# A graph layer on one core: loads that span 128 partitions from one queue, and lower blocks fetched early

### What does this kernel compute?

```python
h = jnp.maximum(_layernorm(x, axis=-1), 0.0)
A_hat = adj + jnp.eye(adj.shape[0], dtype=adj.dtype)
d_inv_sqrt = jnp.sum(A_hat, axis=1) ** (-0.5)
A_norm = d_inv_sqrt[:, None] * A_hat * d_inv_sqrt[None, :]
out = jax.nn.relu(A_norm @ (h @ W.T))
return x + out
```

### What was edited?

Each load is still four transfers, but a transfer now covers one sub-row `u` of all four quadrants, 128 partitions by one run's width, and SP issues all of them. `EARLY` is true: lower blocks of later strips, and the re-read blocks whose degrees are known, are candidates for a fetch at any time that the backlog of PE in the model is below 20. For this, the partial row sums are kept for all 16 strips (`KEEP = G`), those of the far part for two; to make room the pool has 13 blocks, and ACT's discarded output goes into `total` and `fin` instead of a bf16 tile. A session of an accumulator bank ends at its last block.

```diff
-POOL = 14
+POOL = 13
 NACC = 6
-EARLY = False
+EARLY = True
...
-    adj_v = adj.rearrange("(a g u r) (q e) -> g a q r u e", a=NQ, g=G, u=SUB, r=Q, q=NQ)
+    adj_v = adj.rearrange("(a g u r) (q e) -> g a u q r e", a=NQ, g=G, u=SUB, r=Q, q=NQ)
+
+    adj_far = adj.rearrange("(a g u r) (q e) -> g q u a r e", a=NQ, g=G, u=SUB, r=Q, q=NQ)
...
-        far_sums = sb("far_sums", [P, KEEP, NQ * max(plan.far_runs), SUB])
+        far_sums = sb("far_sums", [P, 2, NQ * max(plan.far_runs), SUB])
...
-        junk = sb("junk", [P, 2, RUN * P], BF16)
+
+        junk = (total, fin[:].rearrange("p t d -> p (t d)"))
...
-        def load_quadrants(eng, n, quadrants):
+        def load(eng, n):
+
             run, part = loads[n]
             first, past = run.first * P, (run.first + run.width) * P
-            for q in quadrants:
-                a, c = (part, q) if run.kept else (q, part)
-                to = raw[n % RAW][Q * q:Q * (q + 1), 0:SUB * run.width * P].rearrange("r (u e) -> r u e", u=SUB)
-                eng.dma_start(to, adj_v[run.strip, a, c][:, :, first:past]).then_inc(raw_in[n % RAW], 16)
+            for u in range(SUB):
+                if run.kept:
+                    of = adj_v[run.strip, part, u][:, :, first:past]
+                else:
+                    of = adj_far[run.strip, part, u][:, :, first:past]
+                eng.dma_start(rows_of(n)[:, u], of).then_inc(raw_in[n % RAW], 16)
...
                 if e[0] == "fetch":
                     raw_free(sp, e[1])
-                    load_quadrants(sp, e[1], (0, 1))
+                    load(sp, e[1])
...
-                    nodes_in(sp, xg, e[1], x_in, (0, 1))
+                    nodes_in(sp, xg, e[1], x_in, range(NQ))
...
-                if e[0] == "fetch":
-                    raw_free(act, e[1])
-                    load_quadrants(act, e[1], (2, 3))
-                elif e[0] == "x":
-                    if e[1] >= 1:
-                        act.wait_ge(h_ready, e[1])
-                    nodes_in(act, xg, e[1], x_in, (2, 3))
-                elif e[0] == "sum" and e[2] is not None:
+                if e[0] == "sum" and e[2] is not None:
```

More of the change, by code:

```diff
@@ L5 @@
 F32 = mybir.dt.float32
-BF16 = mybir.dt.bfloat16
 ALU = mybir.AluOpType
@@ L106, in end_session @@
             s = holder.pop(i)
-            s["end"] = len(self.blocks) - 1
             if not rows_left[i]:
@@ L276, in __init__ @@
                     s = holder[i]
+                    s["end"] = len(self.blocks)
                     put(t, "block", len(self.blocks))
@@ L345, in gcn_kernel @@
         ident = sb("ident", [P, P])
-        w_rows = sb("w_rows", [P, D])
         wT = sb("wT", [P, P])
@@ L351, in gcn_kernel @@
         fin = sb("fin", [P, SUB, D])
+        w_rows = fin[:, 0, :]
         stats = sb("stats", [P, SUB, 6])
@@ L465, in _ @@
         def _(sp):
-            sp.dma_start(w_rows[:], w[:, :]).then_inc(w_in, 16)
+            sp.dma_start(w_rows, w[:, :]).then_inc(w_in, 16)
             fins = stores = 0
@@ L559, in _ @@
                     raw_there(act, n)
-                    if run.strip >= KEEP:
-                        act.wait_ge(degree_ready, run.strip - KEEP + 1)
+                    if run.strip >= (KEEP if run.kept else 2):
+                        act.wait_ge(degree_ready, run.strip - (KEEP if run.kept else 2) + 1)
                     sums += 1
@@ L567, in _ @@
                     else:
-                        to = far_sums[:, run.strip % KEEP, NQ * run.number + part, u:u + 1]
-                    nc.scalar.activation(junk[:, sums % 2, 0:run.width * P], rows_of(n)[:, u], ACT.Copy,
+                        to = far_sums[:, run.strip % 2, NQ * run.number + part, u:u + 1]
+                    nc.scalar.activation(junk[sums % 2][:, 0:run.width * P], rows_of(n)[:, u], ACT.Copy,
                                          accum_out=to).then_inc(act_summed, 1)
@@ L624, in _ @@
                     else:
-                        to = far_sums[:, run.strip % KEEP, NQ * run.number + part, :]
+                        to = far_sums[:, run.strip % 2, NQ * run.number + part, :]
                     nc.vector.tensor_reduce(to, rows_of(n), AXX, ALU.add).then_inc(dve_summed, 1)
@@ L651, in _ @@
                     if plan.far_runs[g]:
-                        nc.vector.tensor_reduce(far_sum[:], far_sums[:, g % KEEP, 0:NQ * plan.far_runs[g], :].rearrange(
+                        nc.vector.tensor_reduce(far_sum[:], far_sums[:, g % 2, 0:NQ * plan.far_runs[g], :].rearrange(
                             "p k u -> p u k"), AXX, ALU.add)
@@ L692, in _ @@
             pe.wait_ge(ident_ready, 1)
-            nc.tensor.transpose(aux[:, 0:P], w_rows[:], ident[:]).then_inc(wT_made, 1)
+            nc.tensor.transpose(aux[:, 0:P], w_rows, ident[:]).then_inc(wT_made, 1)
             fins = 0
```

### Where does the old version spend its time?

How to read it: one execution, slowest core, us unless ns; L and a number is a source line. 1 busy time by engine, 2 the same in 40 slices (tenths; PEclk the granted TensorE clock), 3 DMA queues, 4 the chain that set the end, 5 groups by cost and what they waited for, 6 DMA issues and landing times. The chain is left out here.

```text
span 1377.1 us, 12645 instructions
## 1 busy us (share of the span) xinstructions
PE 979.8 (71%) x2305; PEld 432.6 (31%) x2305; DVE 655.4 (48%) x982; ACT 735.5 (53%) x2470; POOL 129.4 (9%) x343
## 2 busy tenths in 40 slices
PE   0014054755858788698787867977859999989987
PEld 0001021322323333243333323423324444444443
DVE  0303314363343654666555535545646566675630
ACT  6877887877878887787685445556520000000001
POOL 0101101011010110110110101001001000000001
PEclk9956576878779899899998988988979999999999
DMA  9999999999999999998999698999989999999951
GB/s 276 335 316 272 297 278 295 336 316 261 307 283 289 335 338 290 255 309 228 287 312 229 157 224 193 228 221 208 222 219 256 259 301 290 285 307 285 279 134 54
DMA packets 251359, 363.79 MB, mean 264 GB/s; under 512 B 27920, under 2 KB 107920, under 8 KB 251280
## 3 DMA queue, kind: packets, MB, share of 16 engines
q1 hardware_dynamic: 134928, 185.72, 50.8%
q10 hardware_dynamic: 116352, 177.26, 47.2%
HBM read 358.68 MB, written 4.19 MB: 263 GB/s over the span
## 5 line engine op out<-in xcount | busy, mean ns | idle before, releaser
L711 PE MATMUL acc<-pool,S 128*128 128x512 f32 x2048 | 959.2, 631 | 252.7 <-DVE pool L615 213.1
L615 DVE STREAM_TRANSPOSE pool<-raw 128x512 f32<-128x512 f32 (+3 forms) x760 | 615.5, 866 | 532.0 <-POOL raw L512 219.3
L569 ACT ACTIVATE junk<-raw 128x512 bf16<-128x512 f32 (+3 forms) x1164 | 657.9, 566 | 283.7 <-DMA raw<-adj 172.9
L711 PEld LDWEIGHTS acc<-pool,S 128*128 128x128 f32 x2048 | 412.0, 204 | 777.8 <-issue 737.1
L569 ACT ACTIVATION_READ_ACCUMULATOR junk<-raw 128x1 f32 x1164 | 217.1, 186 | 0.0
L589 ACT ACTIVATE fin<-aux,factor 128x128 f32<-128x128 f32 x64 | 18.3, 368 | 340.7 <-PE aux L732 233.6
L512 POOL TENSOR_TENSOR raw<-raw,ident 128x32 f32<-128x32 f32 x256 | 56.2, 251 | 620.6 <-DMA raw<-adj 620.6
L722 PE MATMUL fold<-near_sum,same_row 128*32 128x4 f32 x128 | 4.1, 189 | 115.6 <-DVE near_sum L654 115.6
L722 PEld LDWEIGHTS fold<-near_sum,same_row 128*32 128x32 f32 x128 | 2.7, 117 | 128.1 <-DVE near_sum L654 125.1
L528 POOL TENSOR_TENSOR factor<-degree,minus_half 128x4 f32<-128x4 f32 x16 | 16.3, 1018 | 229.9 <-DVE degree L660 162.3
L732 PE MATMUL aux<-wT,total 128*128 128x128 f32 x128 | 20.7, 313 | 20.1 <-DVE total L681 14.2
(11 more groups left out here) (20 smaller groups left out, 25.4 us busy)
## 6 DMA issues: line engine op xcount, KB each, us to landing
raw<-adj SPq DMA_DIRECT2D x560, 256.0 KB, 8.8
raw<-adj ACTq DMA_DIRECT2D x560, 256.0 KB, 9.5
raw<-adj SPq DMA_DIRECT2D x72, 192.0 KB, 7.8
raw<-adj ACTq DMA_DIRECT2D x72, 192.0 KB, 9.1
raw<-adj SPq DMA_DIRECT2D x72, 128.0 KB, 6.0
raw<-adj ACTq DMA_DIRECT2D x72, 128.0 KB, 6.8
raw<-adj SPq DMA_DIRECT2D x72, 64.0 KB, 4.1
raw<-adj ACTq DMA_DIRECT2D x72, 64.0 KB, 4.6
```

The source lines that it names most:

```text
L569: nc.scalar.activation(junk[:, sums % 2, 0:run.width * P], rows_of(n)[:, u], ACT.Copy, accum_out=to).then_inc(act_summed, 1)
L615: last = nc.vector.transpose(to, of)
L711: last = nc.tensor.matmul(acc[s["bank"]][:], S[:, j, t, :], pool_t[:, SUB * home + t].rearrange("p m r -> p (m r)"), start=k == s["begin"] ...
```

### How fast was the old version?

| what | value |
|---|---|
| time, median of 3 (lowest to highest) | 1377.49 us (1376.86 to 1385.41) |
| time of the profiled execution | 1378.94 us |
| its span | 1377.1 us |
| PE / PE weight loads / DVE / ACT / POOL busy | 71% / 31% / 48% / 53% / 9% of the span |
| moved by DMA | 363.79 MB, mean 264 GB/s |
| read from HBM | 358.68 MB |
| share of SP's queue and ACT's queue | 50.8% and 47.2% of 16 engines' span |

### What did the forecast say?

The prediction took the adj stream over the DMA engines as the bound, not PE before the last third. It summed 1377 - 126 - 40 - 15 + 15 to about 1211 us and said 1220, range 1090 to 1400.

### Faster or slower?

The edit cost 161.2% of the run time.

The kernel after takes 3599.49 us (median of 4 runs, 3598.70 to 3599.76) against 1377.17 us of the kernel before in the same comparison: ratio 2.6115, 95% interval 2.5997 to 2.6233. The profiled execution of the kernel after has a span of 3597.6 us.

What follows compares the result with a forecast made beforehand.

Steps and rivals of the forecast that it cites:

- Spreading each transfer over all partitions should lift the other stretches: Adj stream outside 500 to 1150 us: rate up by perhaps a tenth, towards 338 GB/s; counted as 40 us less.
- the 306 GB/s counted on between 500 and 1150 us: Adj stream there: 160 MB at 306 GB/s would take 524 us instead of 650, 126 us less.
- its way to slower: Adj transfers: source beginning with four instead of 32 may use 4 of 16 engines; 85 GB/s, some 4200 us; chance 0.2.
- The gain counted for the rate: Adj stream: 126 us less between 500 and 1150 us, and 40 us less in the other stretches.
- The price of issuing everything from SP: SP's issues: 670 us fit the span, but one-block-wide loads take longer to issue than to move; 15 us more.
- The early blocks: End of the kernel, 119 GB/s over 77 us: giving PE blocks earlier shortens it by some 15 us, at no stream cost.
- the pool slot: Block pool: one slot less was said to be worth a few us.

### Why was the prediction wrong?

The prediction was 1220 us; the kernel after took 3599.5 us against 1377.2 before. **The main cause is the first dimension of the source of each adj transfer: 4 groups instead of 32 rows put each transfer on 4 of the 16 DMA engines.** That change alone, made on the kernel before with its two queues, order and pool kept, took 3603.3 us, the same as the whole change (3599.5 us). With 4, 8 and 16 groups in front (the last two read other rows of the strip; bytes, piece sizes, partitions and queue are those of the kernel after), the rate of the full slices was about 101, 203 and 240 to 290 GB/s, the DMA share 0.27, 0.52 and 0.96, and the time 3599, 1933 and 1470 us. The packet counts fit: a transfer of adj has 4 small packets with 4 groups, 8 with 8, and 16 with 16 groups as in the kernel before; and with 4 groups, four or five packets were in flight at once for 94% of the span. The Trainium skill, "DMA: Bandwidth & Descriptors", section "Why a DMA increments its semaphore by 16 and not by 1", gives the rule that the slowest dimensions of both sides set how many engines (at most 16) a transfer gets; these runs agree with it at 4, 8 and 16.

**The step that failed** is "Spreading each transfer over all partitions should lift the other stretches", which with the 306 GB/s counted on between 500 and 1150 us made the forecast a gain of rate; the kernel after ran at 101 GB/s instead. The step looked only at the destination, 128 partitions, and took it as given that all 16 engines would carry a transfer. The prediction had named what happened, a source that begins with a dimension of four, but only as its way to slower, at a chance of 0.2; it should have led. Nothing in the profile before spoke against it: every large transfer there began with 32 rows, so its full DMA share told only about that shape.

**The size of that alternative** was off as well, 4200 us against 3599.5. It took a quarter of the best slice, 338 GB/s, for 85 GB/s. Four engines moved 101 GB/s, 25.3 GB/s each, and eight 203, 25.4 each; sixteen never reached 16 x 25.3 = 405 in the slices of the kernel before. So four engines by themselves move more than a quarter of what sixteen moved together at best.

**The gain counted for the rate did not come even with all 16 engines.** It was 126 us for 306 GB/s between 500 and 1150 us, once ACT's sums no longer held up half of each load, and 40 us for the wider transfers. With 16 groups of rows in front (other rows of adj), 128 partitions wide and from SP alone, the kernel took 1470.4 us and ran that stretch at 241 GB/s, where the kernel before had 247. That is 219 us less than with 32-partition transfers from SP alone (1689.4 us), but 59 us more than with the same fetches and pool and 32-partition transfers from both queues (1411.5 us). The wide transfers on 16 engines from both queues were not run, so whether the 40 us can be had that way is open.

**The price of issuing everything from SP** was put at 15 us, from issue times: 1552 issues at 432 ns, 670 us, fit in the span. They do fit, and that was not the limit. With all four 32-partition transfers of a load, and the few of x, issued by SP and nothing else changed, the kernel took 1668.0 us, 291 us more, at about 225 GB/s with all 16 engines shown busy; with two queues the first 70 us ran at 306 GB/s, with one at 217. A full busy share thus hid what a second queue brought. Whether the queue or the single group of 32 partitions being written sets the 225 was not separated; the 128-partition transfers at 240 to 290 GB/s from one queue point to the second at least in part. In the first 70 us they ran at 255 GB/s, between the 217 and the 306, so width, as far as these other rows of adj tell, does not make up for all that the second queue brought.

**The early blocks** were to bring 15 us less a few for the pool slot. The early fetches, the pool of 13 and the buffers that make room for them, with the transfers and queues of before, took 1411.5 us, 35 us more than before. DVE's wait for PE to empty pool slots rose with it, from 126.7 to 228.1 us, and between 950 and 1150 us the DMA share dipped to 0.88; which of the three parts did it was not tried. In the kernel after, this and the price of one queue are hidden behind the four engines: the shape alone is as slow as the whole change.

### What carries over to other kernels?

When a transfer is reshaped, look at the first dimension of both sides and not only at how many partitions it fills; in these runs a first dimension of 16 or 32 on the source put the transfer on all 16 engines, and 4 or 8 did not. A DMA share that is flat at a simple fraction (0.27, 0.52), with a flat rate, is the sign that engines are left out, and the number of small packets per transfer went with it: 4, 8 and 16. A full share is no proof that nothing can be gained: the same 16 busy engines moved 225 GB/s from one queue and 306 from two.

### What did the runs show of the hardware?

- A second queue adds nothing where the engines are the limit: the same reshaped transfers from SP and ACT moved 101 GB/s, as from SP alone, with the two queues at 13.9% and 13.0% against 26.8%. The Trainium skill, "DMA: Bandwidth & Descriptors", section "Queues, rings and completion order", states that the two issuing engines have rings on the same 16 engines; these shares agree.
- Four engines moved 25.3 GB/s each when they alone carried the loads, mostly in 2 KB pieces and at a flat rate but for the last 97 us; eight moved 25.4 each in the full slices.
- An issue on SP took a median of 432 ns in the kernel before and 2444 ns in the kernel after, with the same number of bytes per transfer. With the wide transfers of the kernel after it was 2444 ns on 4 engines, 1153 on 8 and 598 on 16: the time of an issue grew as the queue drained more slowly, so it is no measure of the work of issuing alone.
